# Both ends of a cross-attention and feed-forward kernel rearranged: where each piece of TensorE, VectorE and GpSimd work stands

## The chip, the core and the metric

The kernel runs on one core of a Trainium2 chip. The metric is the device time of one execution in microseconds (us); the time shown is the median of three runs.

## The reference

Inputs: `x` of 4 sequences by 256 rows by 128 features, a context of 4 by 512 rows by 96 features, and weights. All is float32. What must be computed, cut to what matters:

```python
def xattn(xn, context):                       # 16 heads of 64
    q, k, v = xn @ Wq, context @ Wk, context @ Wv
    sim  = einsum('bhid,bhjd->bhij', q, k) * 64 ** -0.5
    attn = softmax(sim, axis=-1)
    return einsum('bhij,bhjd->bhid', attn, v) @ Wo + bo

x = x + xattn(layernorm(x), ctx)
t = layernorm(x)
y = t + relu(t @ w1[0] + b1[0]) @ w2[0] + b2[0]   # expert 0 alone has a weight
out = x + layernorm(y) * gamma + beta
```

## The kernel before

Work is cut into 32 units: four sequences times eight pairs of heads. For a unit, TensorE (PE) computes the scores of two heads by two tiles of 128 query rows into four PSUM banks, `score_bank[0]` to `[3]`; VectorE (DVE) takes row maxima (`row_max`, L587); ScalarE (ACT) takes exponentials and their sums (`exp_tile`, L447); DVE inverts the sums (`row_rden`, L592); GpSimd (POOL) scales the rows (`norm`, L292); PE transposes them in 64-by-64 pieces into the banks `ptr_lo` and `ptr_hi` (L820); ACT copies the one bank (L453) and DVE the other (`keep_transposed`, L602); PE multiplies with the values (`times_values`, L833) and ACT keeps the result (`keep_attn`, L459).

Every engine has its own instruction list, written out by hand as one loop over the units (`u` is the unit, `b` the sequence, `p` the pair, `fb = b - 1`), and semaphores hold the lists together; an engine takes its list strictly in order. PE's loop is software-pipelined: in unit `u` it transposes the rows of `u`, computes the scores of `u + 1`, multiplies the values of `u - 1`, projects the queries of `u + 2` (`project_q`, L751) into `ptr_lo` and the keys of `u + 3` into `proj_bank`, and projects one piece of the values of the sequence in use or the next into `pv_bank`. Projections and scores are exact products of a high and a low half of each operand: three matmuls in place of one. ACT keeps the high half (`keep_q_hi`, `keep_k_hi`) and DVE the low one (`keep_q_lo`, L577, `keep_k_lo`, L568). From `FIRST_STACKED` on (L164), the third term of the key projection and that of the value piece are two matmuls of 64 rows each, which PE runs side by side (`rest_of_both`, L782). These units need copies of low halves on the upper partitions; POOL issues the DMAs that make them (`shift_wk`, `shift_wv`, `shift_ctx`, L260 to L277) ahead of its scalings of the slot.

From the second sequence on, some units also carry row work of the sequence before: the output projection of a row tile (`out_project`, L837; slots `p` = 1 and 2), the second layer norm, its transposes (slot 3), the hidden layer (slots 4 and 5) and the second layer (slot 6), mostly in the bank `ptr_hi`. `XT_SLOTS` are the units in which normalised rows of `x` of the next sequence are transposed.

The start, before the loop, makes the first keys and queries with plain float32 matmuls, the first scores, and scales unit 0 on DVE (`first_norm`, L594). DVE's list there is lines 634 to 651. The tail, after the last unit, handles the last sequence as two row tiles, 0 and 1: on PE lines 998 to 1052 (`out_project` in three calls a tile, `tail_values`, L1005, `tail_hidden`, L1013, and the second layer, L1046 to L1052), on ACT 536 to 547, on DVE 703 to 731, on POOL 408 to 413. A float32 matmul stands in the trace as two instructions. The shape that follows an operand in a row is that of the tile of the PE array: `128*64` is 128 rows by 64 columns.

DVE's order in one unit, around the moved reciprocal, and PE's waits at the head of a unit, are these lines:

```python
                if more:
                    row_max(u + 1, 2)
                keep_transposed(u, 1, ptr_hi if more else score_bank[3])
                if more:
                    row_rden(u + 1, 1)
                ...
                    pe.wait_ge(q_lo_made, min(u + 2, UNITS))
                    pe.wait_ge(hi_kept, 2 * u)
```

Of the kernel before, what the change touches and what calls it, by code (L numbers as in the profile page):

```python
# [13 lines left out]
def xattn_ffn_kernel(nc, x, ctxT, Wq, Wk, Wv, Wo, bo, w1, b1T, w2, b2, gamma, beta, out):  # L14
    P = 128
    N, D = x.shape
# [17 lines left out]
    with ExitStack() as ctx:  # L34
# [115 lines left out]
        def cols(b, n):  # L150
            return slice(b * n, b * n + n)
# [9 lines left out]
            return 0 < u < UNITS - 4  # L161


        FIRST_STACKED = 7  # L164

        def stacked(u):
            return u >= FIRST_STACKED and has_piece(u)
# [30 lines left out]
        def y_bank(fb):  # L198

            return proj_bank if fb == LAST - 1 else ptr_hi  # L200

        def xT_bank(g):
            return pv_bank if g == 0 else ptr_hi
# [32 lines left out]
        def _(pool):  # L236
# [118 lines left out]
            for u in range(UNITS):  # L355
                b, p = divmod(u, PAIRS)
                fb = b - 1

                if u == 1:
                    shift_wk()  # L360
                    low_half(wv_lo[:, upper], wv_sb[:, upper], wv_hi[0:C, upper], wv_rest_hi, wv_rest)
                if u == 2:
                    pool.wait_ge(ld_wq[1], 16)
                    split(wq_hi[:, upper], wq_lo[:, upper], wq_sb[:, upper], wq_rest, 0)
                if u == 3:
                    split_ctx(1)
                if u == 4:
                    normalise_x(1)
                if u == 5:
                    shift_ctx(1)  # L370
                if u == 6:
                    shift_wv()
                if u == 7:
                    normalise_x(2)
                if u == 8:
                    x_and_bias()
                if u == 9:
                    split_ctx(2)
                if u in (10, 11):
                    shift_ctx(2, (u - 10,))  # L380
                if u == 13:
                    normalise_x(3)
                if u == 14:
                    split_ctx(3)
                if u == 17:
                    shift_ctx(3)
                if fb >= 0 and p == 2:
                    rstd2(fb, 0)
                if fb >= 0 and p == 3:
                    rstd2(fb, 1)  # L390
                if fb >= 0 and p == 4:
                    biases_of_rows(fb, 0)
                    biases_of_rows(fb, 1)
                if fb >= 0 and p == 7:
                    rstd3(fb)
                if u + 1 < UNITS:
                    norm(u + 1, 0)
                    norm(u + 1, 1)
                if u + 1 < UNITS:
                    norm(u + 1, 2)  # L400
                    norm(u + 1, 3)
                if fb >= 0 and p == 7:
                    finish_rows(fb)
                if b >= 2 and p == 0:
                    store_rows(b - 2)
            store_rows(LAST - 1)

            for t in range(TT):
                rstd2(LAST, t)
            for t in range(TT):  # L410
                biases_of_rows(LAST, t)
            for t in range(TT):
# [3 lines left out]
        def _(act):  # L416
# [74 lines left out]
            for u in range(UNITS):  # L491
                b, p = divmod(u, PAIRS)
                fb = b - 1
                more = u + 1 < UNITS
                if u > 0 and has_piece(u - 1):
                    _, half, kt = piece_of(u - 1)
                    keep_values(piece_number(u - 1), half, kt)
                if not more:
                    keep_attn(u - 1)
                keep_transposed(u, 0)  # L500
                if u + 2 < UNITS:
                    keep_k_hi(u + 2)
                if more:
                    exp_tile(u + 1, 0)
                keep_transposed(u, 1, ptr_lo if more else score_bank[2])
                if more:
                    exp_tile(u + 1, 1)
                if u == 0:
                    keep_values(2, 0, 2)

                rows_slot = fb >= 0 and p == TT_SLOT
                if more and u > 0 and not rows_slot:
                    exp_tile(u + 1, 2)
                if more and u > 0:
                    keep_attn(u - 1)
                if more and rows_slot:
                    exp_tile(u + 1, 2)
                if u + 2 < UNITS:
                    keep_q_hi(u + 2)
                if u == 0:  # L520
                    exp_tile(1, 2)
                if u in XT_SLOTS:
                    keep_xT_hi(XT_SLOTS[u])
                if u == 0:
                    keep_values(3, 0, 3)
                if u == 1:
                    _, half, kt = piece_of(0)
                    keep_values(piece_number(0), half, kt, ptr_hi)
                if rows_slot:
                    keep_tT(fb)  # L530
                if more:
                    exp_tile(u + 1, 3)
                for k in hidden_of(u):
                    keep_hidden(fb, k)
# [15 lines left out]
        def _(dve):  # L550
# [90 lines left out]
            keep_xT_lo(0)  # L641
            keep_q_lo(0, ptr_hi)
            keep_k_lo(1, ptr_lo)
            keep_q_lo(1, pv_bank)
            row_max(0, 0)
            row_max(0, 1)
            row_max(0, 2)
            first_norm(0)
            first_norm(1)
# [3 lines left out]
            for u in range(UNITS):  # L653
# [20 lines left out]
                    row_rden(u + 1, 0)  # L674
                if more:
                    row_max(u + 1, 2)
                keep_transposed(u, 1, ptr_hi if more else score_bank[3])
                if more:
                    row_rden(u + 1, 1)
                if u == 0:  # L680
                    keep_q_lo(2)
                if more:
                    row_max(u + 1, 3)
                    row_rden(u + 1, 2)
                if 0 < u and u + 2 < UNITS:
                    keep_q_lo(u + 2)
                if u in XT_SLOTS:
                    keep_xT_lo(XT_SLOTS[u])
                if more:
# [44 lines left out]
        def _(pe):  # L734
# [100 lines left out]
                ins.then_inc(pv_done, 1)  # L835

            def out_project(fb, t, dst, pairs):  # L837
                for p in pairs:
                    ins = nc.tensor.matmul(dst[:, 0:D], attnT[:, fb % 2, p, cols(t, P)], wo_sb[:, p, :],  # L839
                                           start=(p == 0), stop=(p == PAIRS - 1))  # L840
                if p == PAIRS - 1:
                    ins.then_inc(wo_done, 1)

# [47 lines left out]
            for u in range(UNITS - 1):  # L891
                b, p = divmod(u, PAIRS)
                fb = b - 1
                if u == 0:

                    pe.wait_ge(v_kept, 1)
                else:

                    pe.wait_ge(q_lo_made, min(u + 2, UNITS))

                    pe.wait_ge(hi_kept, 2 * u)
                    if u == 2:
                        pe.wait_ge(v_kept, 5)
                    if u - 1 in XT_SLOTS:
                        pe.wait_ge(xT_lo_made, XT_SLOTS[u - 1] + 1)
                    if fb >= 0 and p - 1 in OUT_SLOTS:
                        pe.wait_ge(x2_made, fb * TT + p - OUT_SLOTS[0])
                    if fb >= 0 and p - 1 == TT_SLOT:
                        pe.wait_ge(tT_kept, fb + 1)
                    if fb >= 0 and hidden_of(u - 1):  # L910
                        pe.wait_ge(hid_kept, fb * 2 + hidden_of(u - 1)[0] + 1)
                    if fb >= 0 and has_second_layer(u - 1) and fb < LAST - 1:
                        pe.wait_ge(y_made, fb + 1)
# [14 lines left out]
                    pe.wait_ge(v_kept, 2)  # L928
                    value_piece(0, 0, 2, pv_bank)
                if u + 2 < UNITS:  # L930
                    pe.wait_ge(lo_kept, 2 * u + 2)
                    if u == 0:
                        pe.wait_ge(wq_lo_made, 1)
                    if u + 2 == 4:
                        pe.wait_ge(wq_rest, 2)
                    if (u + 2) % PAIRS == 0:
                        pe.wait_ge(xT_lo_made, (u + 2) // PAIRS + 1)
                    project_q(u + 2, ptr_lo)

                if u == 1 or u in XT_SLOTS or fb >= 0 and (p in OUT_SLOTS or hidden_of(u) or has_second_layer(u)):  # L940
                    pe.wait_ge(hi_kept, 2 * u + 2)
                if u == 1:
                    pe.wait_ge(wv_rest, 1)
# [61 lines left out]
            def tail_values(t):  # L1005
# [4 lines left out]
                                               probsT[:, u % 2, h, kt, cols(t, P)], start=(kt == 0), stop=(kt == KT - 1))  # L1010
                ins.then_inc(tail_pv, 1)

            def tail_hidden(t):  # L1013
                for c in range(FC):
                    ins = nc.tensor.matmul(tail_hid_bank[t][c // 2][:, cols(c % 2, P)], w1_sb[:, cols(c, P)],
# [25 lines left out]
            for t in range(TT):  # L1041
                pe.wait_ge(t_made, LAST * TT + t + 1)
                nc.tensor.transpose(tail_t_bank[t][:, 0:P], t_sb[:, t, :], ident[:, :]).then_inc(tT_done, 1)
                pe.wait_ge(tT_kept, LAST + t + 1)
                tail_hidden(t)
            for t in range(TT):  # L1046
                for c in range(FC):
                    if c % 2 == 0:
                        pe.wait_ge(tail_relu[c // 2], t + 1)
                    ins = nc.tensor.matmul(tail_t_bank[t][:, 0:D], hid[:, c, cols(t, P)], w2_sb[:, c, :],  # L1050
                                           start=(c == 0), stop=(c == FC - 1))
                ins.then_inc(y_done, 1)  # L1052


# [34 lines left out]
```

## Time and profile before

| what | value |
|---|---|
| median of three runs | 251.81 us (251.74 to 252.12) |
| the profiled execution, its own time | 251.2 us |
| its span, first to last instruction | 249.4 us |
| mean granted clock of TensorE | 0.997 of full speed |
| PE, weight loads, DVE, ACT, POOL busy | 96%, 72%, 75%, 76%, 73% of the span |

Busy time of PE counts from the start of a matmul to its modelled end; matmuls overlap each other, so a busy PE can still be slower than it could be, and distances between starts tell more than busy time. The profiled execution is one of its own, and its time lies 0.61 us under the median.

### The profile page before, as it was taken

Reading aid. Unit: us, or ns where it says so; the run is one execution under the profiler, and the core shown is the slowest. Engines: PE = TensorE matmul, PEld = TensorE weight load, DVE = VectorE, ACT = ScalarE, POOL = GpSimd, SP = SyncE. Lnnn points to the kernel's source line nnn. Section 1 sums busy time; section 2 is a strip of 40 time slices with the busy share of each in tenths; the row PEclk is TensorE's granted clock in tenths of the full one; section 3 lists DMA queues with packets and bytes.
Section 4 is the critical chain, followed back from the end, with each engine's and each line's share of the span. In section 5 each row is a group of like instructions: output and inputs, shape, how many; then the busy total and the mean of one; then the engine's idle time right before and its main releaser. Section 6 shows DMA issues by size and latency. Waiting matters only on the chain.

```text
span 249.4 us, 6455 instructions
## 1 busy us (share of the span) xinstructions
PE 240.3 (96%) x2474; PEld 179.4 (72%) x2474; DVE 186.9 (75%) x471; ACT 190.4 (76%) x481; POOL 182.3 (73%) x226
## 2 busy tenths in 40 slices
PE   7988999999999999999999999999999999999973
PEld 3456777777778787777778787778777877777763
DVE  1688788888889868668888668678888668777345
ACT  3799888998887868896888658988688668986320
POOL 1848899977999559987589566855588675946952
PEclk9999999999999999999999999999999999999998
DMA  6960000013000010000002000000000000000000
GB/s 185 266 183 11 12 3 0 3 34 64 3 0 3 12 25 0 3 0 3 3 0 55 0 1 4 3 0 3 3 0 17 8 3 1 1 3 3 3 21 21
DMA packets 6142, 5.98 MB, mean 24 GB/s; under 512 B 640, under 2 KB 4736, under 8 KB 6112
## 3 DMA queue, kind: packets, MB, share of 16 engines
q1 hardware_dynamic: 5440, 4.26, 6.3%
q0 software_dynamic: 560, 1.11, 2.2%
q8 instruction: 20, 0.33, 0.6%
q10 hardware_dynamic: 112, 0.20, 0.3%
q14 instruction: 10, 0.08, 0.1%
HBM read 3.93 MB, written 0.52 MB: 18 GB/s over the span
## 4 chain that ended last, share of the span: by engine, by line
PE 89%; DVE 4%; ACT 2%; DMA 2%; POOL 1%; issue 1%; POOLq 0%; DVEq 0%
PE pv_bank L833 23%; PE score_bank L803 17%; PE ptr_lo L820 10%; PE ptr_hi L839 4%; PE ptr_hi L820 4%; PE ptr_lo L737 4%; PE proj_bank L786 4%; PE pv_bank L779 2%; PE proj_bank L775 2%; PE proj_bank L774 2%; PE pv_bank L780 2%; PE ptr_hi L854 2%; DMA x_sb<-in_x 2%; PE ptr_hi L862 1%; PE ptr_lo L738 1%; PE ptr_lo L739 1%
## 5 line engine op out<-in xcount | busy, mean ns | idle before, releaser
L292 POOL TENSOR_TENSOR probs<-probs,rden 128x512 f32<-128x512 f32 x125 | 127.3, 1040 | 47.6 <-DVE rden L592 47.4
L447 ACT ACTIVATE probs<-score_bank,negmax 128x512 f32<-128x512 f32 x128 | 87.9, 687 | 12.7 <-DVE negmax L587 12.7
L587 DVE TENSOR_REDUCE negmax<-score_bank 128x1 f32<-128x512 f32 x128 | 84.2, 680 | 0.7
L602 DVE COPY probsT<-ptr_hi 128x512 f32<-128x512 f32 x63 | 43.2, 686 | 25.7 <-PE ptr_hi L820 25.7
L833 PE MATMUL pv_bank<-probsT,values 128*64 128x256 f32 x496 | 60.4, 385 | 0.0
L820 PEld LDWEIGHTS ptr_lo<-ident,probs 64*128 64x128 f32 x504 | 38.8, 138 | 10.7 <-issue 4.8
L833 PEld LDWEIGHTS pv_bank<-probsT,values 128*64 128x64 f32 x496 | 32.8, 136 | 15.6
L820 PE MATMUL ptr_lo<-ident,probs 64*128 64x64 f32 x504 | 42.0, 223 | 1.2 <-POOL probs L292 0.7
L820 PE MATMUL ptr_hi<-ident,probs 64*128 64x64 f32 x504 | 42.4, 224 | 0.0
L820 PEld LDWEIGHTS ptr_hi<-ident,probs 64*128 64x128 f32 x504 | 38.9, 138 | 0.8
L453 ACT ACTIVATE probsT<-ptr_lo 128x512 f32<-128x512 f32 x63 | 37.4, 593 | 2.4 <-PE ptr_lo L820 2.1
L443 ACT ACTIVATE values<-pv_bank 128x512 f32<-128x512 f32 x30 | 18.0, 599 | 22.6 <-PE pv_bank L788 20.8
L803 PE MATMUL score_bank<-k_hi,q_hi 64*128 64x512 f32 x128 | 28.6, 432 | 0.3 <-DVE q_lo L577 0.3
L592 DVE RECIPROCAL rden<-den 128x1 f32<-128x1 f32 x128 | 20.0, 156 | 10.7 <-ACT probs L447 10.7
L803 PE MATMUL score_bank<-k_hi,q_lo 64*128 64x512 f32 x128 | 26.0, 391 | 0.0
L803 PE MATMUL score_bank<-k_lo,q_hi 64*128 64x512 f32 x128 | 25.8, 388 | 0.0
L447 ACT ACTIVATION_READ_ACCUMULATOR probs<-score_bank,negmax 128x1 f32 x128 | 25.7, 200 | 0.0
L568 DVE TENSOR_TENSOR k_lo<-proj_bank,k_hi 128x512 fp32r<-128x512 f32 x31 | 21.1, 682 | 0.5 <-ACT k_hi L439 0.5
L439 ACT ACTIVATE k_hi<-proj_bank 128x512 fp32r<-128x512 f32 x31 | 18.6, 600 | 0.8 <-PE proj_bank L759 0.8
L577 DVE SCALAR_TENSOR_TENSOR q_lo<-ptr_lo,q_hi 128x256 fp32r<-128x256 f32 x30 | 12.7, 424 | 5.1 <-ACT q_hi L435 4.9
L803 PEld LDWEIGHTS score_bank<-k_hi,q_hi 64*128 64x128 f32 x128 | 13.0, 188 | 1.8 <-DVE q_lo L577 0.7
L803 PEld LDWEIGHTS score_bank<-k_hi,q_lo 64*128 64x128 f32 x128 | 12.7, 184 | 2.0
(176 smaller groups left out, 381.7 us busy)
## 6 DMA issues: line engine op xcount, KB each, us to landing
ctx_sb<-in_ctxT SPq DMA_DIRECT2D x1, 576.0 KB, 8.4
wq_sb<-in_Wq SPq DMA_DIRECT2D x2, 256.0 KB, 5.1
wo_sb<-in_Wo SPq DMA_DIRECT2D x1, 512.0 KB, 9.4
w_sb<-in_w SPq DMA_DIRECT2D x2, 256.0 KB, 7.8
wk_sb<-in_Wk SPq DMA_DIRECT2D x2, 192.0 KB, 5.0
wv_sb<-in_Wv SPq DMA_DIRECT2D x2, 192.0 KB, 5.0
x_sb<-in_x SPq DMA_DIRECT2D x1, 384.0 KB, 6.7
ctx_hi<-ctx_hi POOLq DMA_DIRECT2D x3, 128.0 KB, 2.4
```

The costliest lines, as they stand in the source:

```text
L292: nc.gpsimd.tensor_tensor(probs[:, u % 2, i, :], probs[:, u % 2, i, :], rden[:, u % 2, i:i + 1].to_broadcast([P, NK]), ALU.mult).then_inc( ...
L439: nc.scalar.activation(k_hi[:, u % 3, :], src[:, :], ACT.Copy).then_inc(k_hi_made, 1)
L443: nc.scalar.activation(values[:, kt, cols(half, HALF)], src[:, :], ACT.Copy).then_inc(v_kept, 1)
L447: nc.scalar.activation(probs[:, u % 2, i, :], score_bank[i][:, :], ACT.Exp, bias=negmax[:, u % 2, i:i + 1], accum_out=den[:, u % 2, i:i + ...
L453: nc.scalar.activation(probsT[:, u % 2, :, :, cols(2 * qt, DH)], src[:, :].rearrange("k (h t q) -> k h t q", h=2, t=KT), ACT.Copy).then_in ...
L568: nc.vector.tensor_tensor(lo, full, hi.bitcast(F32), ALU.subtract).then_inc(s_made, 1)
L587: nc.vector.tensor_reduce(negmax[:, u % 2, i:i + 1], score_bank[i][:, :], AX_X, ALU.max, negate=True).then_inc(maxed, 1)
L592: nc.vector.reciprocal(rden[:, u % 2, i:i + 1], den[:, u % 2, i:i + 1]).then_inc(rden_made, 1)
L602: nc.vector.tensor_copy(probsT[:, u % 2, :, :, cols(2 * qt + 1, DH)], src[:, :].rearrange("k (h t q) -> k h t q", h=2, t=KT)).then_inc(hi_ ...
L803: ins = nc.tensor.matmul(score_bank[2 * qt + h][:, :], qq[r, s, q], kk[r, s3, :], start=(term == 0), stop=(term == 2))
L820: ins = nc.tensor.transpose(dst[:, cols(h * KT + kt, DH)], probs[r, u % 2, 2 * qt + h, cols(kt, P)], ident[r, r])
L833: ins = nc.tensor.matmul(pv_bank[cols(h, DH), 0:NQ], values[:, kt, c:c + DH], probsT[:, u % 2, h, kt, :], start=(kt == 0), stop=(kt == KT ...
```

## The change

It does the following.

- `FIRST_STACKED` is 6 instead of 7; POOL issues `shift_wv` in slot 5 behind `shift_ctx(1)` instead of in slot 6, normalises the rows of sequence 2 in slot 6 instead of 7, and computes `x_and_bias` in slot 7 instead of 8.
- From unit 3 on, queries are projected into `score_bank[0]` instead of `ptr_lo`. PE's transposes no longer wait for the low half of the queries (unit 1 still does), only for ACT's copy out of `ptr_lo`; the projection waits for the first exponential of unit `u + 1`.
- In units without row work, but not in unit 0, DVE computes the second reciprocal of unit `u + 1` ahead of the copy of the second transposes.
- In the start, DVE computes the low half of query 1 behind the first two row maxima instead of ahead of them.
- In the tail, the output projection of the last sequence is computed as two halves of 64 columns; POOL starts the bias additions when both row tiles are normalised; the first two of four steps of the second layer of tile 0 stand ahead of the hidden layer of tile 1.

```diff
-        FIRST_STACKED = 7
+        FIRST_STACKED = 6
...
+        def q_bank(u):
+            return ptr_lo if u == 2 else score_bank[0]
+
+        def has_rows(u):
+            b, p = divmod(u, PAIRS)
+            return u in XT_SLOTS or b > 0 and bool(p in OUT_SLOTS or hidden_of(u) or has_second_layer(u))
...
                 if u == 5:
                     shift_ctx(1)
+                    shift_wv()
                 if u == 6:
-                    shift_wv()
+                    normalise_x(2)
                 if u == 7:
-                    normalise_x(2)
-                if u == 8:
                     x_and_bias()
...
             for t in range(TT):
                 rstd2(LAST, t)
+            pool.wait_ge(t_made, LAST * TT + TT)
             for t in range(TT):
                 biases_of_rows(LAST, t)
...
                 if u + 2 < UNITS:
-                    keep_q_hi(u + 2)
+                    keep_q_hi(u + 2, q_bank(u + 2))
...
-            keep_q_lo(1, pv_bank)
             row_max(0, 0)
             row_max(0, 1)
+            keep_q_lo(1, pv_bank)
             row_max(0, 2)
...
+                early = more and u > 0 and not has_rows(u)
+                if early:
+                    row_rden(u + 1, 1)
                 keep_transposed(u, 1, ptr_hi if more else score_bank[3])
-                if more:
+                if more and not early:
                     row_rden(u + 1, 1)
                 if u == 0:
-                    keep_q_lo(2)
+                    keep_q_lo(2, q_bank(2))
...
                 if 0 < u and u + 2 < UNITS:
-                    keep_q_lo(u + 2)
+                    keep_q_lo(u + 2, q_bank(u + 2))
...
             def out_project(fb, t, dst, pairs):
                 for p in pairs:
-                    ins = nc.tensor.matmul(dst[:, 0:D], attnT[:, fb % 2, p, cols(t, P)], wo_sb[:, p, :],
-                                           start=(p == 0), stop=(p == PAIRS - 1))
+                    for c in (cols(0, DH), cols(1, DH)) if fb == LAST else (slice(0, P),):
+                        ins = nc.tensor.matmul(dst[c, 0:D], attnT[:, fb % 2, p, cols(t, P)][:, c], wo_sb[:, p, :],
+                                               start=(p == 0), stop=(p == PAIRS - 1))
...
-                    pe.wait_ge(q_lo_made, min(u + 2, UNITS))
+                    pe.wait_ge(lo_kept, 2 * u)
+                    if u == 1:
+                        pe.wait_ge(q_lo_made, 3)
...
                 if u + 2 < UNITS:
-                    pe.wait_ge(lo_kept, 2 * u + 2)
                     if u == 0:
+                        pe.wait_ge(lo_kept, 2)
                         pe.wait_ge(wq_lo_made, 1)
+                    else:
+                        pe.wait_ge(exped, 4 * (u + 1) + 1)
...
-                    project_q(u + 2, ptr_lo)
-
-                if u == 1 or u in XT_SLOTS or fb >= 0 and (p in OUT_SLOTS or hidden_of(u) or has_second_layer(u)):
+                    project_q(u + 2, q_bank(u + 2))
+
+                if u == 1 or has_rows(u):
                     pe.wait_ge(hi_kept, 2 * u + 2)
...
+            def tail_second(t, chunks):
+                for c in chunks:
+                    if c % 2 == 0:
+                        pe.wait_ge(tail_relu[c // 2], t + 1)
+                    ins = nc.tensor.matmul(tail_t_bank[t][:, 0:D], hid[:, c, cols(t, P)], w2_sb[:, c, :],
+                                           start=(c == 0), stop=(c == FC - 1))
+                if c == FC - 1:
+                    ins.then_inc(y_done, 1)
...
                 nc.tensor.transpose(tail_t_bank[t][:, 0:P], t_sb[:, t, :], ident[:, :]).then_inc(tT_done, 1)
+                if t == 1:
+                    tail_second(0, (0, 1))
                 pe.wait_ge(tT_kept, LAST + t + 1)
                 tail_hidden(t)
-            for t in range(TT):
-                for c in range(FC):
-                    if c % 2 == 0:
-                        pe.wait_ge(tail_relu[c // 2], t + 1)
-                    ins = nc.tensor.matmul(tail_t_bank[t][:, 0:D], hid[:, c, cols(t, P)], w2_sb[:, c, :],
-                                           start=(c == 0), stop=(c == FC - 1))
-                ins.then_inc(y_done, 1)
+            tail_second(0, (2, 3))
+            tail_second(1, range(FC))
```

## Rows read from the trace of the kernel before

**Rows 1.** The page, chain that ended last: shares of the span by engine.
```profile
PE 89%; DVE 4%; ACT 2%; DMA 2%; POOL 1%; issue 1%; POOLq 0%; DVEq 0%
```

**Rows 2.** The chain in order of time, middle (start us, length us, what): units 6, 7.
```profile
55.20 1.44 PE score_bank L803 x12
...
61.59 1.45 PE score_bank L803 x12
...
67.80 1.44 PE score_bank L803 x12
```

**Rows 3.** The timeline of the start (start us, us, instruction, idle before).
```profile
10.86 0.40 PE L803 MATMUL score_bank<-k_hi,q_lo 64*128 64x512 f32 x2
...
10.92 0.41 DVE L577 SCALAR_TENSOR_TENSOR q_lo<-pv_bank,q_hi 128x256 fp32r<-128x256 f32 x1
...
11.30 1.89 DVE L587 TENSOR_REDUCE negmax<-score_bank 128x1 f32<-128x512 f32 x3
...
13.36 0.69 ACT L447 ACTIVATE probs<-score_bank,negmax 128x512 f32<-128x512 f32 x1
...
21.46 0.24 PE L820 MATMUL ptr_lo<-ident,probs 64*128 64x64 f32 x1 [0.66 <-POOL probs L292]
```

**Rows 4.** POOL's timeline in slots 5 and 6; from the DMA view, time to landing.
```profile
51.42 1.03 POOL L292 TENSOR_TENSOR probs<-probs,rden 128x512 f32<-128x512 f32 x1 [1.03 <-DVE rden L592]
...
55.65 0.56 POOL L258 DMA_DIRECT2D wv_hi<-wv_lo  x1
...
wv_lo<-wv_lo POOLq DMA_DIRECT2D x1, 256.0 KB, 3.2
```

**Rows 5.** Waits of the transposes' line L820 for the queries: us in total, times.
```profile
  DVE q_lo L577: 1.1, 1
```

**Rows 6.** The timeline of ACT and of DVE in unit 6.
```profile
58.44 0.21 ACT L447 ACTIVATION_READ_ACCUMULATOR probs<-score_bank,negmax 128x1 f32 x1
...
58.45 0.68 DVE L602 COPY probsT<-ptr_hi 128x512 f32<-128x512 f32 x1
```

**Rows 7.** The chain in order of time, tail (start us, length us, what).
```profile
229.87 1.31 PE proj_bank L839 x10
...
234.19 0.64 PE proj_bank L839 x4
234.84 1.02 PE pv_bank L1009 x16
235.86 0.87 PE score_bank L1009 x16
236.73 0.43 PE proj_bank L839 x2
...
243.45 0.89 PE ptr_hi L1050 x8
```

**Rows 8.** The timeline of the last unit: weight loads, POOL, ACT and DVE.
```profile
233.48 0.58 PEld L820 LDWEIGHTS score_bank<-ident,probs 64*128 64x128 f32 x16
...
229.87 3.04 POOL L292 TENSOR_TENSOR probs<-probs,rden 128x512 f32<-128x512 f32 x3 [0.22 <-DVE rden L592]
...
229.29 0.21 ACT L447 ACTIVATION_READ_ACCUMULATOR probs<-score_bank,negmax 128x1 f32 x1
...
229.04 0.68 DVE L602 COPY probsT<-ptr_hi 128x512 f32<-128x512 f32 x1
```

**Rows 9.** The timeline of the tail: normalised tiles on DVE, additions on POOL.
```profile
239.06 0.35 DVE L564 TENSOR_SCALAR t_sb<-x,mv,rs 128x128 f32<-128x128 f32 x1 [0.93 <-POOL rs L241]
...
241.01 0.45 POOL L314 TENSOR_TENSOR x2b<-x,rows 128x128 f32<-128x128 f32 x1
...
241.08 0.47 DVE L564 TENSOR_SCALAR t_sb<-x,mv,rs 128x128 f32<-128x128 f32 x1 [0.93 <-POOL rs L241]
```

**Rows 10.** The timeline of the tail: DVE's sums of the second layer.
```profile
244.38 0.29 DVE L717 TENSOR_TENSOR y_sb<-ptr_hi,tb 128x128 f32<-128x128 f32 x1 [0.28 <-PE ptr_hi L1050]
...
245.28 0.29 DVE L717 TENSOR_TENSOR y_sb<-ptr_lo,tb 128x128 f32<-128x128 f32 x1
```

## The prediction

> **What bounds the kernel now.** I read the chain of waits first. It lies on PE for 89% of the span [rows 1], so I asked where it leaves PE. In the middle it does not: the pieces are PE alone, and the scores of one unit follow those of the last by a fixed time. That is 61.59 − 55.20 = 6.39 us for a unit whose key and value projections are not stacked, and 67.80 − 61.59 = 6.21 us for the first stacked one [rows 2]. An edit there pays only if it takes PE work or a PE stall away. At the start PE still waits for POOL at 21.46 us, and before that the chain runs over VectorE (DVE) and ScalarE (ACT) [rows 3]. After about 229 us PE, DVE, ACT and POOL take turns over two row tiles. So each end has to be followed instruction by instruction, and the 30 units between them almost only by PE's work.
>
> **The change, part by part.**
>
> *One more stacked unit (first stacked 6 instead of 7).* Unit 6 becomes like unit 7: 6.39 → 6.21, **−0.18 us** [rows 2]. It now needs the two DMAs that copy the value weights to the upper partitions, so POOL issues them in slot 5. Each issue takes about 0.56 us and the slower one lands 3.2 us later [rows 4]. In slot 5 POOL sat idle for 1.03 us before its first scaling at 51.42 [rows 4]; two issues are 1.12, so that scaling slips by at most 0.09. The data has landed by about 55, some 5 us before PE reads it, near 60 us. The normalisation and the residual-plus-bias that move up one slot each fill time that the moved work leaves. If POOL were late here the next to wait would be the transposes; I cost it at nothing.
>
> *Queries in a bank of scores, and the removed wait.* Transposes no longer wait for the low half of the queries. In the whole trace that wait ended an idle stretch once, 1.1 us of weight loads [rows 5]. That one is in the start, where POOL's scaling was later still [rows 3], and the start keeps its wait anyway. The new wait is for the first exponential of the next unit; ACT issues it ahead of the copy that PE waited for before, so it is always earlier. **0**, with a bound of some 0.4 us gained, if each of about 20 row units hid 0.02 us here.
>
> *Second reciprocal ahead of the copy (units without row work, not unit 0).* In unit 6 the copy began at 58.45, while the sum that this reciprocal needs was out at 58.44 + 0.21 = 58.65 [rows 6]. So DVE idles 0.2 us, and the copy and the maximum queued behind it slip by about that. PE reads the copied half only ahead of the next scores at 61.59 [rows 2]. POOL gets its factor earlier, but PE is not waiting for POOL. **0**.
>
> *The start: low half of query 1 behind two row maxima.* The first maximum began at 11.30; its scores, third pair of matmuls at 10.86 + 0.40, were ready at about 11.26 [rows 3]. So the query's 10.92 to 11.30 lay in time in which DVE had to wait anyway, and the move gains at most 0.04. In its new place it takes up to 0.38 us between the second and the third maximum. The three ended at 13.19, and the third exponential began at 13.36 because ACT was busy [rows 3]: 0.17 to 0.2 us of the delay is covered and about 0.19 is not. Behind that exponential on ACT stand the copy that frees PE's bank, then transposes, copy, reciprocal, and POOL's scaling that ends the wait at 21.46. **+0.19 us**, bounds −0.04 and +0.38; I take the row of the exponential as the nearest.
>
> *The last projections as two halves of 64 columns.* A run of matmuls in the full 128*128 form that follows one in the 128*64 form, or the other way, takes longer than its own pace. Eight of the full form in a row take 0.89 us, 0.111 each [rows 7]. The first ten of the projection take 1.31 instead of 1.11: 0.20 lost. The four after the transposes take 0.64 instead of 0.44: 0.20. The two before the residual take 0.43 instead of 0.22: 0.21. In the other direction the first tile of the last values takes 1.02 and the second, which follows its own form, 0.87: 0.15 [rows 7]. The values of unit 30 lose the same 0.15 behind the projection, by that row. With halves, the projection has the form of the values. Its pace is that row's: sixteen in 0.87, so four halves (one pair of heads) take 0.22, as two full ones do now. What goes is 0.20 + 0.15 + 0.05 (after the transposes one switch stays, at 0.15) + 0.15 + 0.21 = **−0.76**; I take **−0.74**, since the last values need copies by ACT and DVE that then end just ahead of them. Two covers are checked. The last transposes began at 233.48 and move to 233.13; POOL's scaling for them ended at 229.87 + 3.04 = 232.91 [rows 8]. But unit 30 has the early reciprocal: DVE's copy at 229.04 now waits for the sum at 229.29 + 0.21 = 229.50 [rows 8], so the fourth maximum and the last scaling slip, by my estimate 0.1. That just fits.
>
> *POOL's biases behind both normalised tiles.* The second normalised tile took 0.47 beside a POOL addition that began at 241.01, the first 0.35 alone [rows 9]: **−0.12**. The biases then end near 242.4 less the shift, well ahead of the second layer's sum that needs them. By the Trainium skill (SBUF — State Buffer, Who interferes with whom) VectorE and GpSimd share a port pair that one of them holds for its whole instruction; by that alone the tile would wait until 241.46 and 0.38 would go instead of 0.12, a sum lower by 0.26; the row shows less, and I keep the row.
>
> *Half of the second layer of tile 0 ahead of tile 1's hidden layer.* Four matmuls, 0.44 us [rows 7], move into a time in which PE waits for ACT's copy. DVE's sum for tile 0 waited 0.28 for PE and then follows DVE's own work; the next began 245.28 − 244.38 = 0.90 later, where three DVE operations need about 0.77 [rows 10]. So 0.28 + 0.13, about **−0.40**, bounds 0.28 and 0.44.
>
> **Sum:** −0.18 + 0.19 − 0.74 − 0.12 − 0.40 = −1.25 us. The profiled execution took 251.2 us with a span of 249.4, so 249.95 with 248.15. The median of the runs, 251.81, lies 0.61 above that execution; I carry the difference over: **250.56 us**.
>
> **Rivals.**
>
> *The halves run one after another.* If the second half's weights wait for the first half's matmul, a pair of heads takes 4 × 0.111 = 0.44 instead of 0.22. Eight pairs stand ahead of the residual of tile 0: +1.76, less 0.74 of switches. Tile 1's eight pairs then take 3.5 us, some 1.3 longer than DVE needs to come to them. With the other terms (−0.12 − 0.40 + 0.01) that is about +1.8: 253.6 us, **slower**. Against it: the values have this form, columns 0 to 63 and 64 to 127 in turn, and run sixteen in 0.87 [rows 7]. It decides if a half takes over 0.08 us. The Trainium skill (TensorE: Matmul & The Clock Gate, Part 3: Packing small matmuls) says a weight load overlaps running matmuls only where the row group differs, and both halves use all rows; that speaks for this rival, and [rows 7] speak against it. Chance 4%.
>
> *No switch is saved*, because what costs is the change of operands and not of the form: −1.25 + 0.74 = −0.51, 251.3 us. For it: the switches are priced from the difference of runs, not seen by themselves. Chance 8%.
>
> *POOL sets the end in unit 30.* If the early reciprocal delays the last scaling by 0.4 instead of 0.1, the transposes wait 0.3: −0.95, 250.86. Chance 10%.
>
> *The bank of scores pays in the middle*, 0.4 us: −1.65, 250.15. Chance 7%.
>
> *The start loses all of 0.38, half the switches stay, and the second layer gives its lower bound*: −0.18 + 0.38 − 0.37 − 0.12 − 0.28 = −0.57, 251.24 us, just outside the range. Chance 5%.
>
> **How the numbers follow.** The forecast has 66%. The range takes it with the third and fourth rival and the bounds of the start: from 249.9 (250.15 less half the runs' spread of 0.38) to 251.2 (250.86 with +0.19 in the start and the same spread). What it leaves out is 17%. This kernel's runs can tell 0.2%, 0.5 us, from no change. Faster by more: the forecast, third and fourth rival and half of the second, 87%. Within: the rest of the second and the fifth, 9%. Slower: 4%.
>
> **What would show it.** Right: the stretch of unit 6 shrinks from 6.39 to 6.21; the third exponential near 13.55 and PE's first wait for POOL ending near 21.65; no excess over 0.22 per pair in the last projections; the residual of tile 0 about 0.74 nearer to the unit-30 scores; the normalised tile 1 at 0.35; the second sum of the second layer about 1.25 earlier against the start of the tail. Wrong: halves whose starts lie 0.1 apart, a wait of the last transposes for POOL, or a first exponential that begins ahead of 12.0.

## The result and the profile after

The changed kernel takes **250.65 us** (median of 17 runs, 250.13 to 250.95), the kernel before, measured beside it, 251.77: ratio 0.9953, 95% interval 0.9939 to 0.9967. The forecast was 250.56. The profiled execution after took 250.47 us with a span of 248.7.

One thing has to be taken out before the two traces are laid side by side. The first load of x ended DVE's first idle stretch at 4.92 us before and at 5.45 after, 0.53 later, and no edit touches that load. Other runs differ as much, and so does the stretch from that landing to the first scores (5.38 before, 5.45 after, 5.20 to 5.93 in the runs below). So I compare lengths between fixed points: from the first scores (10.30 before, 10.90 after) and from the scores of unit 31 (225.87 and 226.27). From the first scores to the last output operation on DVE it is 236.78 before and 235.45 after, **−1.33**. The forecast sum was −1.25, the medians differ by 1.12.

The timeline of the kernel after, first the start, then POOL and PE in the middle, then the last unit, then the tail:

```profile
10.90 0.50 PE L816 MATMUL score_bank<-k_hi,q_hi 64*128 64x512 f32 x2 [0.27 <-DVE q_lo L586]
...
11.90 1.29 DVE L596 TENSOR_REDUCE negmax<-score_bank 128x1 f32<-128x512 f32 x2 [0.30 <-PE score_bank L816]
13.11 0.41 DVE L586 SCALAR_TENSOR_TENSOR q_lo<-pv_bank,q_hi 128x256 fp32r<-128x256 f32 x1
...
14.15 0.69 ACT L456 ACTIVATE probs<-score_bank,negmax 128x512 f32<-128x512 f32 x1
...
22.26 0.24 PE L833 MATMUL ptr_lo<-ident,probs 64*128 64x64 f32 x1 [0.65 <-POOL probs L301]
...
94.33 4.13 POOL L301 TENSOR_TENSOR probs<-probs,rden 128x512 f32<-128x512 f32 x4 [2.81 <-DVE rden L601]
...
97.25 0.48 PE L816 MATMUL score_bank<-k_hi,q_hi 64*128 64x512 f32 x2
...
104.37 0.47 PE L816 MATMUL score_bank<-k_hi,q_hi 64*128 64x512 f32 x1
...
229.94 0.16 DVE L601 RECIPROCAL rden<-den 128x1 f32<-128x1 f32 x1 [0.41 <-ACT probs L456]
230.02 0.67 DVE L611 COPY probsT<-ptr_hi 128x512 f32<-128x512 f32 x1
...
231.44 2.04 POOL L301 TENSOR_TENSOR probs<-probs,rden 128x512 f32<-128x512 f32 x2 [0.22 <-DVE rden L601]
...
233.60 0.60 PEld L833 LDWEIGHTS score_bank<-ident,probs 64*128 64x128 f32 x16
...
240.83 0.34 DVE L573 TENSOR_SCALAR t_sb<-x,mv,rs 128x128 f32<-128x128 f32 x1 [0.93 <-POOL rs L250]
...
241.25 0.45 POOL L323 TENSOR_TENSOR x2b<-x,rows 128x128 f32<-128x128 f32 x1 [0.46 <-DVE t_sb L573]
...
244.55 0.29 DVE L730 TENSOR_TENSOR y_sb<-ptr_lo,tb 128x128 f32<-128x128 f32 x1
```

- *Start* [rows 3]: the low half of query 1 now stands between the second and the third maximum. The third exponential starts 14.15 − 10.90 = 3.25 behind the first scores (3.06 before), and PE's wait for POOL ends at 11.36 (11.17 before): +0.19.
- *Last unit* [rows 8]: DVE idles 0.41 for the early reciprocal and copies only then. POOL's last two scalings start at 231.44 and end at 233.48, and only 0.12 later PE loads its weights for the last transposes.
- *Tail* [rows 9, 10]: the second normalised tile takes 0.34 where it took 0.47, with POOL's addition behind it. From its start to the second sum of the second layer it is 244.55 − 240.83 = 3.72 (4.20 before).

The chain in order of time, middle and tail, of the kernel after:

```profile
56.00 1.44 PE score_bank L816 x12
...
62.23 1.44 PE score_bank L816 x10
...
230.27 1.09 PE proj_bank L854 x20
231.36 1.73 PE pv_bank L846 x16
...
233.73 0.61 PE score_bank L833 x16
234.34 0.59 PE proj_bank L854 x8
234.93 0.87 PE pv_bank L1029 x16
...
236.67 0.24 PE proj_bank L854 x4
...
237.04 0.30 DVE x L620
...
241.56 0.48 PE ptr_hi L1037 x4
```

Unit 6 takes 62.23 − 56.00 = 6.23 instead of 6.39 [rows 2]. Every switch of form priced in the prediction is gone [rows 7]: 1.31 became 1.09, 1.02 became 0.87, 0.43 became 0.24; only the 0.15 behind the transposes stayed (0.59). But the last sixteen transposes cost 0.61 in the chain. The residual of tile 0 starts 10.77 behind the scores of unit 31, 11.42 before: −0.65.

### The profile page after: what moved, and what is told of

Same layout as the page of the kernel before. It is cut to its first block, busy times and chain, and to the rows that moved or that the text cites. A ratio compares the mean times of both kernels' runs of the same rounds, so it can differ in the third digit from the quotient of the medians.

```text
span 248.7 us, 6521 instructions
## 1 busy us (share of the span) xinstructions
PE 240.0 (97%) x2506; PEld 179.2 (72%) x2506; DVE 187.1 (75%) x471; ACT 191.3 (77%) x481; POOL 182.4 (73%) x226
## 4 chain that ended last, share of the span: by engine, by line
PE 89%; DVE 4%; DMA 2%; POOL 1%; ACT 1%; issue 1%; POOLq 0%; DVEq 0%
PE pv_bank L846 23%; PE score_bank L816 18%; PE ptr_lo L833 9%; PE ptr_hi L854 4%; PE ptr_hi L833 4%; PE proj_bank L799 4%; PE score_bank L750 4%; PE pv_bank L792 2%; PE proj_bank L788 2%; PE pv_bank L793 2%; PE proj_bank L787 2%; DMA x_sb<-in_x 2%; PE ptr_hi L869 2%; PE ptr_hi L877 1%; PE score_bank L751 1%; PE score_bank L752 1%
## 5 line engine op out<-in xcount | busy, mean ns | idle before, releaser
L833 PEld LDWEIGHTS ptr_lo<-ident,probs 64*128 64x128 f32 x504 | 39.3, 138 | 9.6 <-issue 4.7
L586 DVE SCALAR_TENSOR_TENSOR q_lo<-score_bank,q_hi 128x256 fp32r<-128x256 f32 x29 | 12.3, 424 | 3.2 <-ACT q_hi L444 2.9
```

The source lines that it names most:

```text
L833: ins = nc.tensor.transpose(dst[:, cols(h * KT + kt, DH)], probs[r, u % 2, 2 * qt + h, cols(kt, P)], ident[r, r])
```

## The experiments

Each is the changed kernel with one thing undone or altered. The lengths are differences of starts in each run's own trace, so what differs ahead of the first scores drops out of them; the medians keep it. "Middle" runs from the scores of unit 2 to those of unit 31, "residual" from the scores of unit 31, "second sum" from the start of the second normalised tile.

| kernel | PE's wait for POOL ends, behind first scores | middle | residual | second tile | second sum | median us |
|---|---|---|---|---|---|---|
| before | 11.17 | 203.91 | 11.42 | 0.47 | 4.20 | 251.77 |
| after | 11.36 | 203.52 | 10.77 | 0.35 | 3.72 | 250.65 |
| e1 | 11.17 | 203.50 | 10.76 | 0.35 | 3.72 | 250.04 |
| e2 | 11.36 | 203.51 | 11.42 | 0.35 | 3.72 | 251.08 |
| e3 | 11.36 | 203.47 | 10.69 | 0.35 | 3.72 | 250.26 |
| e4 | 11.38 | 203.47 | 10.75 | 0.35 | 3.72 | 250.57 |
| e5 | 11.37 | 203.77 | 10.69 | 0.35 | 3.72 | 250.57 |
| e6 | 11.36 | 203.63 | 10.75 | 0.47 | 5.76 | 251.95 |
| e7 | 11.37 | 203.46 | 11.39 | 0.35 | 3.72 | 251.83 |
| e8 | 11.18 | 203.43 | 10.69 | 0.35 | 3.72 | 250.04 |
| e9 | 11.38 | 203.48 | 10.78 | 0.35 | 4.08 | 250.82 |
| e10 | 11.36 | 203.46 | 10.75 | 0.47 | 3.84 | 250.49 |

**e1, the start undone.**

```diff
+            keep_q_lo(1, pv_bank)
             row_max(0, 0)
             row_max(0, 1)
-            keep_q_lo(1, pv_bank)
```

> The changed kernel with the low half of query 1 put back ahead of the row maxima. Theory (the move costs 0.19 us through the third exponential): the third exponential starts 3.06 us behind the first scores instead of 3.25, the transposes of unit 1 start 11.17 us behind the first scores instead of 11.36, and the rest keeps its lengths, so the time is 0.19 below the changed kernel's, near 250.45. Rival (POOL's scaling ends PE's wait whatever VectorE does, and the 0.19 comes from somewhere else at the start): 11.36 stays, and so does 250.65.

Measured: 11.17, and 250.04 us (ratio to the kernel before 0.9928, 0.9904 to 0.9953). The timeline of this run:

```profile
11.12 0.41 DVE L586 SCALAR_TENSOR_TENSOR q_lo<-pv_bank,q_hi 128x256 fp32r<-128x256 f32 x1
11.51 1.89 DVE L596 TENSOR_REDUCE negmax<-score_bank 128x1 f32<-128x512 f32 x3
...
13.57 0.69 ACT L456 ACTIVATE probs<-score_bank,negmax 128x512 f32<-128x512 f32 x1
```

The first maximum follows the query's half without a gap, as it did before. The theory holds: this part of the change is a loss of 0.19. The times show more than that, 0.6, which the lengths do not confirm; this run's first scores are 0.39 earlier than those of the changed kernel's profile.

**e2, the full form.**

```diff
-                    for c in (cols(0, DH), cols(1, DH)) if fb == LAST else (slice(0, P),):
+                    for c in (slice(0, P),):
```

> The changed kernel with the last projections back in the full form of 128 columns. Theory (a change between the forms 128*128 and 128*64 costs 0.15 to 0.21 us each time): ten full matmuls take 1.31 us, four 0.64, two 0.43, the first tile of the last values 1.02, and the residual of tile 0 starts 0.55 to 0.70 us later behind the scores of unit 31 than the 10.77 of the changed kernel, the lower value because the small wait of the last transposes for POOL then goes; time near 251.25. Rival (the cost comes with new operands, not with the form; the gain of the changed kernel has another source): no more than 0.1 us later, time near 250.7.

Measured: 11.42, 0.65 more. The chain of this run:

```profile
230.03 1.31 PE proj_bank L854 x10
231.35 1.88 PE pv_bank L846 x16
...
233.87 0.50 PE score_bank L833 x16
234.37 0.64 PE proj_bank L854 x4
235.01 1.02 PE pv_bank L1029 x16
...
236.90 0.43 PE proj_bank L854 x2
```

All of the prices of [rows 7] are back with the form, though the operands of the halves are the same tiles. "No switch is saved" is out. The transposes are at 0.50: with PE this late they no longer meet POOL's last scaling.

**e3, no early reciprocal in unit 30.**

```diff
-                early = more and u > 0 and not has_rows(u)
+                early = more and u > 0 and not has_rows(u) and u + 2 < UNITS
```

> The changed kernel, but unit 30 takes its second reciprocal behind the copy again. Theory (the early reciprocal holds up the copy, the fourth maximum and POOL's last scaling by 0.1 to 0.2 us, and the last transposes wait 0.11 for it): the last sixteen transposes take 0.50 us in the chain instead of 0.61, and the residual of tile 0 starts 0.1 us earlier, 10.67 behind the scores of unit 31; time 0.1 lower, near 250.55, which the times alone can hardly tell. Rival (the copies by ScalarE and VectorE behind the transposes set the end of that stretch, or the gap has another source): 10.77 within 0.02.

Measured: 10.69, 0.08 nearer. In its timeline POOL's last three scalings run on, as in [rows 8]:

```profile
230.11 3.04 POOL L301 TENSOR_TENSOR probs<-probs,rden 128x512 f32<-128x512 f32 x3 [0.21 <-DVE rden L601]
```

They end at 233.15, and the transposes cost 0.50 in the chain. So the halves alone are worth 11.42 − 10.69 = 0.73, and the early reciprocal takes 0.08 of it back.

**e4, the old bank of the queries** (both waits put back as well).

```diff
-            return ptr_lo if u == 2 else score_bank[0]
+            return ptr_lo
```

> The changed kernel with the queries back in the bank of the transposes, and the waits back that belong to it. Theory now, after the trace (the bank and the wait made units 13, 21 and 29 shorter by 0.08 us each, which was forecast as nothing): these three go back from 7.12, 7.13 and 7.45 to 7.21, 7.21 and 7.53, and the stretch from the scores of unit 2 to those of unit 31 goes from 203.52 to about 203.76; time near 250.9. Rival (the 0.24 comes from the early reciprocals or from POOL's work one unit ahead): the stretch stays at 203.52 within 0.04, and the time at 250.65.

Measured: 203.47. My reading of the trace fell here: the middle had become 0.39 shorter, 0.17 of that in unit 6, the rest in the three stretches that the scores of units 13, 21 and 29 open, and I put these down to the bank. They stay short without it (7.13, 7.12 and 7.44). The bank is worth nothing, within 0.05.

**e5, no early reciprocal at all.**

```diff
-                early = more and u > 0 and not has_rows(u)
+                early = False
```

> The changed kernel with the second reciprocal behind the copy in every unit. The run before left the bank of the queries out as the source of the 0.08 us in each of units 13, 21 and 29. Theory (POOL ended PE's wait there: without the early reciprocal POOL idles about 0.21 ahead of the second scaling of units 12, 20 and 28, its four additions end later, and the second transposes of the next unit wait for its scaling): units 13, 21 and 29 go back to 7.21, 7.21 and 7.53, the stretch from the scores of unit 2 to those of unit 31 from 203.52 to about 203.76, and the residual of tile 0 comes 0.08 nearer to the scores of unit 31 than 10.77; time near 250.8. Rival (neither bank nor reciprocal but the order of POOL's early work, or nothing that repeats): the stretch stays within 0.04 of 203.52.

Measured: the three stretches are back at 7.19, 7.21 and 7.53, the middle at 203.77, 0.25 more; the residual at 10.69. Its timeline:

```profile
94.12 1.04 POOL L301 TENSOR_TENSOR probs<-probs,rden 128x512 f32<-128x512 f32 x1 [2.79 <-DVE rden L601]
95.38 3.04 POOL L301 TENSOR_TENSOR probs<-probs,rden 128x512 f32<-128x512 f32 x3 [0.21 <-DVE rden L601]
...
97.08 0.48 PE L816 MATMUL score_bank<-k_hi,q_hi 64*128 64x512 f32 x2
...
98.53 0.14 PEld L833 LDWEIGHTS ptr_lo<-ident,probs 64*128 64x128 f32 x1 [0.25 <-issue]
...
104.27 0.51 PE L816 MATMUL score_bank<-k_hi,q_hi 64*128 64x512 f32 x2
```

POOL waits 0.21 for its second factor, and its fourth scaling of unit 12 ends 95.38 + 3.04 − 97.08 = 1.34 behind the scores of unit 13. PE's weight load for the transposes of that tile comes 0.11 later, after 0.25 of idleness. In the changed kernel the four scalings run on and end 94.33 + 4.13 − 97.25 = 1.21 behind the scores, and the stretch takes 104.37 − 97.25 = 7.12 where it takes 104.27 − 97.08 = 7.19 here. The reciprocals concerned are computed in units 11, 19 and 27, which are slot 3 of their sequences. These do carry row work (the second layer norm and its transposes), but `has_rows` names only the output projection, the hidden layer, the second layer and `XT_SLOTS`, so the early order holds in them too. The expectation had one link wrong: POOL's additions come behind these scalings and have no part in it; it is the transposes of the same unit that wait. The mechanism (POOL ends PE's wait, and the reciprocal moves it) holds.

**e6, three parts undone together**: first stacked unit 7, POOL's biases tile by tile, the second layer of tile 0 behind both hidden layers.

```diff
-        FIRST_STACKED = 6
+        FIRST_STACKED = 7
...
-            pool.wait_ge(t_made, LAST * TT + TT)
...
-                if t == 1:
-                    tail_second(0, (0, 1))
...
-            tail_second(0, (2, 3))
+            tail_second(0, range(FC))
```

> The changed kernel with three parts undone, each read in its own place: first stacked unit 7, POOL's biases tile by tile, the second layer of tile 0 behind both hidden layers. Theory (the three add up as priced): unit 6 takes 6.39 instead of 6.225 us; the second normalised tile 0.47 instead of 0.345; from its start to the second sum of the second layer 4.20 instead of 3.72, of which 0.12 is the tile; nothing else moves, so 0.17 + 0.12 + 0.36 = 0.65 more, near 251.3. Rival (they are not independent: the second layer's move gains only because the tile ends earlier): the last length stays under 4.08, and the time under 251.2.

Measured: unit 6 at 6.39 and the tile at 0.47, as expected; the second sum at 5.76 instead of 4.20. The stretches of this run (PE, PEld, DVE, ACT and POOL busy, then the granted clock):

```profile
238.00:240.00 2.00, 1.07 (x14) 0.63 (x9) 1.02 (x4) 0.28 (x1) 0.72 (x3) 1.00 0.23 66
240.00:242.00 2.00, 1.34 (x10) 0.96 (x10) 0.99 (x3) 0.90 (x3) 1.92 (x6) 0.96 0.00 0
242.00:244.00 2.00, 2.00 (x9) 2.00 (x10) 0.00 (x0) 0.63 (x2) 0.37 (x1) 0.50 0.00 0
244.00:246.00 2.00, 2.00 (x15) 2.00 (x14) 0.96 (x4) 0.00 (x0) 0.00 (x0) 0.68 0.00 0
```

PE was busy 2.41 of the 4 us ahead of 242, then its granted clock stood at 0.50, that is 1.2 of 2.4 GHz, in 242 to 244. Five of ten executions had a mean clock of 0.989 to 0.990 and took 252.39 to 252.68; the other five took 250.26 to 251.51. The profiled execution is one of the first five. So this run prices two of its three parts and not the third.

**e9, only the second layer late**, to price that part by itself (the last two pieces of the diff of e6).

> The changed kernel with only the second layer of tile 0 put back behind both hidden layers. The run that undid three parts together could not price this one, because TensorE's granted clock stood at 0.50 from 242 to 244 us in it. Theory 1 (the move is worth the 0.36 us forecast and nothing else): from the start of the second normalised tile to the second sum of the second layer 4.08 us instead of 3.72, the clock 1.0 to the end, time near 251.0. Theory 2 (the move also fills an idle stretch of TensorE, and the clock falls without it, since the projections as halves end sooner): at least in a good part of the executions the granted clock is 0.50 for some 2 to 3 us after 241, that length is 5.6 us, and the time lies 2 us above the others, near 252.5.

Measured: in the profiled execution the clock held, and the second sum came at 4.08, +0.36. The timeline:

```profile
240.38 0.35 DVE L573 TENSOR_SCALAR t_sb<-x,mv,rs 128x128 f32<-128x128 f32 x1 [0.93 <-POOL rs L250]
...
243.57 0.29 DVE L730 TENSOR_TENSOR y_sb<-ptr_hi,tb 128x128 f32<-128x128 f32 x1 [0.28 <-PE ptr_hi L1037]
244.46 0.29 DVE L730 TENSOR_TENSOR y_sb<-ptr_lo,tb 128x128 f32<-128x128 f32 x1
```

In 3 of 12 executions the mean clock was 0.989 to 0.990, and these took 251.93 to 252.37; the other nine have a median of 250.59. The first theory holds for the execution whose trace was kept: 0.36. The times alone do not show this 0.36, as the nine lie no higher than the changed kernel's 250.65. The second theory holds in a part of the executions, which take some 1.7 more than the nine; none of them left a trace, so that their clock fell in the tail is read from e6 (5.76 there). In the 17 runs of the changed kernel, and in the 78 of the eight experiments that keep this move, the mean clock never fell under 0.995.

**e10, only the biases early** (the second piece of the diff of e6).

> The changed kernel with only POOL's biases put back tile by tile. Theory (an addition of POOL beside the second normalised tile costs it 0.12 us): that tile takes 0.47 us instead of 0.345, the second sum of the second layer starts 3.84 us behind its start instead of 3.72, and the time is 0.12 above the changed kernel's, too little for the times to tell. Rival (the tile is longer but the wait of its reader hides it): 0.47, and still 3.72.

Measured: 0.47 and 3.84, +0.12, by the rows of its timeline:

```profile
240.59 0.47 DVE L572 TENSOR_SCALAR t_sb<-x,mv,rs 128x128 f32<-128x128 f32 x1 [0.93 <-POOL rs L250]
...
244.44 0.29 DVE L729 TENSOR_TENSOR y_sb<-ptr_lo,tb 128x128 f32<-128x128 f32 x1
```

**e7, the two sides of the columns one after the other.**

```diff
-                for p in pairs:
-                    for c in (cols(0, DH), cols(1, DH)) if fb == LAST else (slice(0, P),):
+                sides = (cols(0, DH), cols(1, DH)) if fb == LAST else (slice(0, P),)
+                for c in sides:
+                    for p in pairs:
```

> The changed kernel with the same half matmuls in another order: within each call all left halves of the columns, then all right halves. Theory (the halves cost nothing because a left and a right one lie side by side in the array, in turn): one side alone runs at the pace of a full matmul, 0.111 us for each record; the first twenty records take 2.2 us instead of 1.09, eight 0.89 instead of 0.44, four 0.44 instead of 0.22, and the residual of tile 0 comes up to 1.78 us later, near 12.5 us behind the scores of unit 31; with the longer projection of tile 1 the time is 1.8 to 3 above the changed kernel's, 252.4 to 253.7. Rival (a half costs half because it loads half of the columns, whatever stands beside it): 10.77 within 0.1, time 250.65.

Measured: the residual at 11.39, +0.62, and 251.83 us, about 1.2 more; the second normalised tile starts 16.02 behind the scores of unit 31 instead of 14.56. The chain of this run:

```profile
230.28 1.47 PE proj_bank L855 x17
...
234.95 0.59 PE proj_bank L855 x8
...
237.32 0.22 PE proj_bank L855 x4
237.54 2.87 PE score_bank L855 x32
```

Between the two theories. While one side stands alone, its matmuls start 0.109 us apart, the pace of the full form (eight in 0.89). But the other side does not wait for all of it: of the first twenty, the second side starts at 230.77, beside the seventh of the first. Groups of eight and of four lose nothing (0.59, 0.22); of the first twenty, seventeen take 1.47 and the other three run among the first values, where all twenty took 1.09; and 32 of tile 1 take 2.87, where in turn they take 32 × 0.0545 = 1.74 (their starts run from 236.72 to 238.37 in the changed kernel).

**e8, the two losses put right**: the diffs of e1 and e3 together.

> The changed kernel with two of its places put right: the low half of query 1 ahead of the row maxima again, and no early reciprocal in unit 30. Theory (the two runs that did one each add up): transposes of unit 1 at 11.17 us behind the first scores, the residual of tile 0 at 10.69 behind the scores of unit 31, units 13, 21 and 29 still short; 0.19 + 0.08 below the changed kernel's 250.65, near 250.4, and 1.4 below the kernel before, ratio near 0.9945. Rival (the earlier start is taken up by a later wait): no lower than 250.65.

Measured: 250.04 us against 251.50 for the kernel before, measured beside it, ratio 0.9944 (0.9927 to 0.9961). The lengths are 11.18 and 10.69, and from the first scores to the last output operation 235.10, 0.35 less than in the changed kernel. Of this, 0.18 and 0.08 are the two places; the rest lies in the middle (203.43), where no edit of this run accounts for it. The times of e8 and of the changed kernel were not taken beside each other, and the intervals of their ratios overlap, so the order of the two rests on the lengths.

## Why the forecast came out, point by point

The terms, as forecast and as measured (e for the run that isolates it):

| term | forecast | measured |
|---|---|---|
| unit 6 stacked | −0.18 | −0.17 (unit 6 in e6) |
| bank of scores, removed wait | 0 | 0 within 0.05 (e4) |
| early reciprocal in the middle | 0 | **−0.25** (e5) |
| start | +0.19 | +0.19 (e1) |
| halves | −0.74 | −0.73 (e2, e3) |
| early reciprocal in unit 30 | 0, "just fits" | **+0.08** (e3) |
| POOL's biases | −0.12 | −0.12 (e10) |
| second layer | −0.40 | −0.36 (e9) |
| sum | −1.25 | −1.36 (−1.33 from first scores to last output) |

**Where it was wrong.** The step "POOL gets its factor earlier, but PE is not waiting for POOL" failed twice, with opposite signs. In the middle the claim rested on the chain, which shows no POOL there, because a wait of this kind is put down to "issue" and lasts a quarter of a microsecond. Three of the thirty units did have it: PE runs through the stretch from the scores of unit 12 to those of unit 13 in 6.46 us, where the stretch ahead takes 8.0, and POOL, which starts on unit 12 some 3.5 us into it and needs four scalings and a gap, is not done in time. The timeline of the kernel before has it: POOL's scalings end 94.94 + 3.04 − 96.62 = 1.36 behind the scores of unit 13, and 0.11 later PE loads.

```profile
94.94 3.04 POOL L292 TENSOR_TENSOR probs<-probs,rden 128x512 f32<-128x512 f32 x3 [0.21 <-DVE rden L592]
...
96.62 0.51 PE L803 MATMUL score_bank<-k_hi,q_hi 64*128 64x512 f32 x2
...
98.09 0.14 PEld L820 LDWEIGHTS ptr_lo<-ident,probs 64*128 64x128 f32 x1 [0.24 <-issue]
```

In unit 30 the prediction checked the cover, put the slip at 0.1 and said that it just fits. POOL's scaling did slip, from 232.91 − 225.87 = 7.04 to 233.48 − 226.27 = 7.21 behind the scores of unit 31, 0.17 and not 0.1; with PE earlier by the gain of the halves, 0.08 of it came through. That is the third rival's mechanism at a quarter of its price (0.3). The prediction named "a wait of the last transposes for POOL" as a sign of being wrong, and it was there.

**Where it was right.** The start went by the row of the third exponential and hit 0.19. The halves hit the price of the switches, and the first rival (one after another) is out: in the changed kernel a left and a right half start 0.005 us apart and the next pair 0.1 later. By the Trainium skill (TensorE: Matmul & The Clock Gate, Part 3: Packing small matmuls) loads overlap running matmuls only where the row group differs. The trace does not agree for these halves, which share all rows and differ in columns: a load takes 0.14 us, yet twenty matmuls take 1.09, 0.0545 each, and e7 shows that it is the alternation that halves the time of a matmul. The bank of scores, whose fourth rival would have given 0.4, gave nothing. The second layer came out 0.04 under the forecast, within its bounds: DVE's first sum now follows its own work, and PE's last four chunks set the second sum. From the scores of unit 31 to that sum it is 244.55 − 226.27 = 18.28, 19.41 before: 1.13 nearer, where the prediction gave about 1.25 as the sign; the 0.08 of unit 30 and the 0.04 are what is missing.

**The level.** That the median came within 0.09 us is in part luck. The terms of the sum missed mainly by −0.25, +0.08 and +0.04, and together by only −0.11. The forecast also added 0.61 us to the profiled execution to come to the median, as in the kernel before. In the kernel after the median lies only 0.18 above the profiled execution, 0.43 less, but the first scores of that execution came 0.60 later than in that of before, so that its span, forecast at 248.15, came to 248.7. These two nearly cancel as well, and nothing in the prediction foresaw either.

## What to carry to other kernels

Price a run of matmuls by the pace within its form and count the switches between forms by themselves: here each full-form run beside a half-form one paid 0.15 to 0.21 us, and running a full matmul as two alternating halves of the columns costs nothing and saves them. Before an edit that moves another engine's input is costed at nothing, compare that engine's end with PE's readiness in every kind of unit, the short one behind a long one first, since the chain names the engine with most of the time and not the one that is late in three units of thirty. And when traces that differ by half a microsecond are compared, take lengths from a fixed instruction of the kernel, because the first load alone moved by that much.

## What had not been expected of the hardware

Work that is moved into an idle stretch of PE can be worth more than its own length. With the second layer late, 5 of 10 executions of e6 and 3 of 12 of e9 had a mean granted clock of 0.989 to 0.990 and took 1.9 and 1.7 us longer than the others (medians); in the one of them that was traced, the profiled execution of e6, the clock stood at 0.50 in the tail. In 17 runs of the changed kernel no mean clock was that low. The profile of e6 shows PE busy 1.07 and 1.34 us in the two stretches of 2 us ahead of the fall, where the changed kernel has 1.06 and 1.83. The profiled execution of e9 has 1.06 and 1.46 there and its clock held, so the rows do not tell what decides between two executions of such a kernel.

That the granted clock has two levels and follows how busy the array has been is what the Trainium skill (TensorE: Matmul & The Clock Gate, Part 1: The HAM clock gate) says. The rows of e6 agree: 1.00 and 0.50, the lower one behind 4 us in which PE was busy for 2.41.

The kernel before has the same late second layer, but only 6 of its 98 runs beside these took over 253 us (253.44 to 253.87). Its PE was busier there, 1.27 and 1.49; whether that is the reason was not tried.
